# Local attention layers: the output projection folded into the value projection, on the chip

## The chip, the cores and the metric

The kernel runs on the 8 cores of one Trainium2 chip. Every core computes one element of the batch by itself, with the same program and the same weights; nothing is exchanged. The metric is the device time in microseconds of the slowest core. Before the change its median over 2 runs is 335.16 us (335.13 to 335.2).

## The reference

The input is `x`, 8 x 128 tokens x 128 features. Three stages follow, each of them on a layer norm of `x` and added to it.

1. Eight blocks of a linear attention with a 512-wide feed-forward part (called blocks here).
2. One gated attention with exponential decay over 4 heads, with a second input.
3. Six local layers, each an attention with 16 heads of 64 and a gated feed-forward part. This is the attention, shortened:

```python
qkv = x @ Wqkv                        # 128 -> 3 * 1024
q, k, v = split(qkv, 3)               # 16 heads of 64
q, k = l2norm(q) * qs, l2norm(k) * ks
q = q * cos * scale + rotate_half(q) * sin * scale     # k likewise, with 1 / scale
attn = softmax(where(mask, -max, q @ k.T * 8))         # a window of 32 back
out = attn @ v                        # per head, 128 x 64
x = out.reshape(n, 1024) @ Wo + x     # 1024 -> 128
```

So a head h contributes `attn_h @ (x @ Wv_h) @ Wo_h`, where `Wv_h` is 128 x 64 and `Wo_h` is 64 x 128. This equals `attn_h @ (x @ (Wv_h @ Wo_h))`, with a product of weights of 128 x 128 that does not depend on the input.

## The kernel before

Every engine has its own stream of instructions, written by hand in the order in which it executes; semaphores carry the dependences. No scheduler reorders anything. Weights come from memory on SyncE's queue, in the order in which the program issues them; those of the local layers (`w3`, 2.58 MB each) go into three buffers, of which one is refilled when the layer that used it is done.

All arithmetic is fp32. In the trace each fp32 matmul appears as two records (two weight loads and two matmuls), and a transpose as one.

A local layer treats its 16 heads in four quads of four. On TensorE: projections of queries and keys of a quad (256 + 256 columns in one PSUM bank), two projections of the values (512 columns, 8 heads each), then per quad a transpose of the rotated queries and keys (`turn_qk`) and the scores, four matmuls that use half of the array's rows each. VectorE multiplies the queries and keys by tables of cosine and sine (`rotate`, products `a` and `b`), sums squares for their norms, adds, and takes row maxima (`maxima`). GpSimd computes inverse norms by a power and does the rotation of the first two quads. ScalarE squares, copies banks to SBUF (`fetch_qk`, `fetch_v`, `fetch_p`) and takes the exponentials (`exps`). Then, per quad, VectorE normalises the softmax weights (`normalise_p`), TensorE transposes them (`turn_p`) and multiplies them with the values (`weigh`). The weighing of a head gives 64 rows, so two heads of a pair go to the lower and the upper half of a bank's partitions. VectorE (`fetch_o`, three quads) or ScalarE (the last) copies the result to SBUF, and TensorE multiplies it with `Wo`, two pairs of heads per quad (`project_out`), accumulating in bank 0, which a matmul with the identity has filled with the residual `xa`. Then both engines read bank 0 (`xms`, `xmid`), and the feed-forward part follows.

`keep_clock(n, bank)` issues n bf16 matmuls with the identity whose results nobody reads (fillers, line 228). They stand where TensorE would wait, and their numbers are in the `FILL_` tables.

In a block there are three such places: ahead of the projection that ends the attention (8 fillers, waiting for `vv`), and ahead of the transposes of the two norms (7 each, waiting for `xn`).

Of the kernel before, what the change touches and what calls it, by code (L numbers as in the profile page):

```python
# [36 lines left out]
FILL_TURN = {('qk', 1): 0, ('p', 2): 1}  # L37
FILL_S = [2, 2, 2, 2]
FILL_AV = [2, 0, 0, 0]
# [17 lines left out]
W_QK, W_VV, W_O3, W_G3, W_D3 = 0, 2 * INNER, 3 * INNER, 3 * INNER + PAIRS * D, 3 * INNER + PAIRS * D + 2 * DI  # L57
# [3 lines left out]
V_BANKS = [6, 7]  # L61
S_BANKS = [(4, 5), (6, 7)]
O_BANKS = [1, 5]
KQ_BANKS = [1, 4]
X_BANK = 1
SLOTS = 3
# [38 lines left out]
def program(nc, A):  # L105
    ctx = ExitStack()
    with ctx:
# [53 lines left out]

        w3 = [sb(f"w3_{i}", [128, W3_COLS]) for i in range(SLOTS)]
        xs, xa, xms, xmid, xnf = (sb(n, [128, S]) for n in ("xs", "xa", "xms", "xmid", "xnf"))
        sq3 = [sb(f"sq3_{i}", [128, 8, DH]) for i in range(2)]
        a3 = [sb(f"a3_{i}", [128, 8, DH]) for i in range(QUADS)]
        b3 = [sb(f"b3_{i}", [128, 8, DH]) for i in range(QUADS)]
# [9 lines left out]
        v3 = sb("v3", [128, HEADS, DH])  # L176
        ot3 = sb("ot3", [128, PAIRS, S])
        gl3, uu3 = sb("gl3", [128, 3, S]), sb("uu3", [128, 3, S])

        o_ps = [ps[b][:, 0:256].rearrange("p (j s) -> p j s", j=2) for b in O_BANKS]  # L180
# [5 lines left out]
        def _(sp):  # L186
# [16 lines left out]
            for n in range(LAYERS):  # L203
                if n >= SLOTS:
                    sp.wait_ge(sem("f3_ps"), n - SLOTS + 1)
                sp.dma_start(w3[n % SLOTS][:, :], A["w3"][n]).then_inc(sem(f"w3_in{n}"), 16)
# [11 lines left out]
        def _(pe):  # L218
# [22 lines left out]

            def attn_block(n):
# [10 lines left out]
                keep_clock(FILL_V if n else FILL_V0, 6)  # L253
# [4 lines left out]
                keep_clock(FILL_LN, 6)  # L258
                turn_norm(ln_block(n, 0))
                row_bias(ps[3][:, 0:D], R_BLOCK + RB * n + D)  # L260
                pe.wait_ge(sem("x1_ready"), n + 1)
# [11 lines left out]
                keep_clock(FILL_LN, 6)  # L273
# [10 lines left out]

            keep_clock(FILL_BACK, 6)
# [52 lines left out]
            def queries_keys(l, t):  # L338
# [8 lines left out]
                if t >= 2:  # L347
                    pe.wait_ge(sem("ab_ready"), 2 * (QUADS * l + t - 1))
# [3 lines left out]
            def values(l):  # L352

                for b, half in zip(V_BANKS, range(2)):
                    at = W_VV + 512 * half
                    pe.matmul(ps[b][:, :], xs[:, :], w3[l % SLOTS][:, at:at + 512], start=True, stop=True)\  # L356
                        .then_inc(sem("v3_ps"), 1)

            def turning(l, key, parts, ready, count):
# [3 lines left out]
                keep_clock(FILL_TURN.get(key, 0), 2 + m % 2)  # L363
# [9 lines left out]
            def scores(l, t):  # L373

                if t >= 2:
                    pe.wait_ge(sem("exp_sb"), QUADS * l + t - 1)
# [16 lines left out]
            def weigh(l, t):  # L393

                if t >= 2:
                    pe.wait_ge(sem("o_sb"), (QUADS - 1) * l + t - 1)
                keep_clock(FILL_AV[t], O_BANKS[t % 2])
                pe.wait_ge(sem("turn_sb"), NT * l + turn_at["p", t] + 1)
                for j in range(2):
                    for p in range(2):  # L400
                        m = pe.matmul(ps[O_BANKS[t % 2]][64 * p:64 * p + 64, S * j:S * j + S], v3[:, 4 * t + 2 * j + p, :],  # L401
                                      pt3[t % 2][:, 2 * j + p, :], start=True, stop=True, skip_group_check=True)
                m.then_inc(sem("av_ps"), 1)

            def project_out(l, t):

                if t < QUADS - 1:
                    pe.wait_ge(sem("o_sb"), (QUADS - 1) * l + t + 1)
                else:
                    pe.wait_ge(sem("o_last_sb"), l + 1)  # L410
                for j in range(2 * t, 2 * t + 2):
                    m = pe.matmul(ps[0][:, 0:S], w3[l % SLOTS][:, W_O3 + D * j:W_O3 + D * j + D], ot3[:, j, :],  # L412
                                  start=False, stop=(j == PAIRS - 1))
                if t == QUADS - 1:
                    m.then_inc(sem("m_ps"), 1)

            def layer(l):
# [7 lines left out]
                values(l)  # L425
                queries_keys(l, 2)
                queries_keys(l, 3)
                turn_qk(l, 0)
                scores(l, 0)
                pe.wait_ge(sem("v_sb"), 2 * l + 2)  # L430
                turn_qk(l, 1)
                scores(l, 1)
# [7 lines left out]
                turn_p(l, 0)  # L440
                weigh(l, 0)
                turn_p(l, 1)
                project_out(l, 0)
# [4 lines left out]
                project_out(l, 1)  # L448
                weigh(l, 3)
                project_out(l, 2)  # L450
                project_out(l, 3)
# [36 lines left out]
        def _(act):  # L488
# [6 lines left out]

            def attn_block(n):
# [5 lines left out]
                act.activation(act1[:, :], ps[3][:, 0:D], ACT.Gelu_apprx_tanh).then_inc(sem("act_sb"), 1)  # L502
                for c, b in enumerate((6, 7, 0, 1)):
# [5 lines left out]
                fetch_table(ACT.Exp)  # L509

# [29 lines left out]
            def squares(l, t):  # L540
# [7 lines left out]
                act.activation(sq3[t % 2][:, :, :], ps[(t + 1) % 2][:, :].rearrange("p (h e) -> p h e", e=DH), ACT.Square)\  # L548
# [74 lines left out]
        def _(dve):  # L623
# [138 lines left out]
            def rotate(l, t):  # L762

                if t == 0:
                    for bank, h, m, ready, at in ((KQ_BANKS[0], K_HEADS, 1, "k0_sq_sb", l + 1),
# [4 lines left out]
                        for i, dst in enumerate((a3, b3)):  # L770
                            ins = dve.tensor_tensor(dst[0][:, h, :], ps[bank][:, 0:256].rearrange("p (h e) -> p h e", e=DH),
                                                    tabs[:, l, i, m, :].unsqueeze(1).to_broadcast([128, 4, DH]), ALU.mult)
                            if m == 0:
                                ins.then_inc(sem("ab_ready"), 1)
# [257 lines left out]
```

## Time and profile before

| | |
|---|---|
| median of the runs | 335.16 us |
| profiled execution | 335.05 us |
| its span, slowest core (6) | 333.3 us |
| spans of all cores | 321.9 to 333.3 us |
| TensorE busy | 292.8 us, 88% |
| VectorE busy | 188.2 us, 56% |
| ScalarE busy | 168.2 us, 50% |
| GpSimd busy | 99.5 us, 30% |
| blocks, one | 13.4 us |
| local layers, one | 33.3 us |

The profile is that of one execution and of its slowest core. Busy TensorE includes the fillers, 102.4 us of records in all, so its share does not say that it bounds. The time outside the span (1.75 us here) is what lies before the first and after the last instruction.

### The profile page before, as it was taken

The numbers are of one execution on the slowest core, as the hardware profiler recorded it, in microseconds if no ns is written. First come the engines' busy times: TensorE is split into PE (matmuls) and PEld (weight loads), VectorE is DVE, ScalarE is ACT, GpSimd is POOL, SyncE is SP. The second block draws the span as 40 slices with busy tenths as digits, with TensorE's granted clock in tenths as the row PEclk, the third lists the DMA queues.
The fourth block names the chain that finished last, engine by engine and source line by source line (L and its number), as shares of the span: only waits on it lengthen the run. The fifth ranks groups of instructions, "written<-read, shape, count | busy, mean of one in ns | idle before, by whom it ended". The sixth has DMA issues, their size and how long they took to land.

```text
span 333.3 us, 4667 instructions; the slowest of 8 cores (321.9 to 333.3 us)
## 1 busy us (share of the span) xinstructions
PE 292.8 (88%) x1634; PEld 177.3 (53%) x1634; DVE 188.2 (56%) x551; ACT 168.2 (50%) x448; POOL 99.5 (30%) x149
## 2 busy tenths in 40 slices
PE   3997787887878788899998999899989998999796
PEld 2455354453553443457645764576457645664564
DVE  1544535536446335785378537853785378538753
ACT  1253334432533341476556655665566556655762
POOL 1010210120101101690069006900690069007800
PEclk9999999999999997988888888888888888889999
DMA  7999992000000000000081008100710000000000
GB/s 134 313 342 297 336 332 97 0 0 0 2 1 0 0 2 0 0 3 1 1 250 69 0 2 253 66 1 0 245 75 0 2 0 0 2 1 2 1 2 8
DMA packets 3769, 23.65 MB, mean 71 GB/s; under 512 B 801, under 2 KB 1697, under 8 KB 2977
## 3 DMA queue, kind: packets, MB, share of 16 engines
q1 hardware_dynamic: 3746, 23.36, 22.0%
q8 instruction: 13, 0.21, 0.3%
q14 instruction: 10, 0.08, 0.1%
HBM read 23.29 MB, written 0.07 MB: 70 GB/s over the span
## 4 chain that ended last, share of the span: by engine, by line
PE 48%; DVE 22%; POOL 10%; issue 9%; ACT 9%; DMA 1%; SPq 0%; POOLq 0%; DVEq 0%; ACTq 0%
PE ps L228 8%; PE ps L366 5%; PE ps L401 4%; PE ps L412 4%; POOL inv L905 3%; POOL ln_r L874 3%; ACT cc L570 3%; PE ps L471 3%; PE ps L349 3%; PE ps L356 3%; PE ps L263 2%; PE ps L222 2%; DVE xn L634 2%; PE ps L268 2%; DVE rden L663 2%
## 5 line engine op out<-in xcount | busy, mean ns | idle before, releaser
L228 PE MATMUL ps<-ident_h 128*128 128x512 bf16 x353 | 102.4, 413 | 0.6
L874 POOL TENSOR_TENSOR ln_r<-ln_v,minus_half 128x1 f32<-128x1 f32 x25 | 13.6, 544 | 175.7 <-DVE ln_v L632 175.7
L228 PEld LDWEIGHTS ps<-ident_h 128*128 128x128 bf16 x353 | 34.8, 105 | 31.3 <-issue 8.0
L905 POOL TENSOR_TENSOR inv<-ss,minus_half 128x4 f32<-128x4 f32 x42 | 44.0, 1064 | 1.0
L494 ACT ACT_TABLE_LOAD x29 | 37.2, 1283 | 1.2 <-PEq L1024 0.7
L505 ACT ACTIVATE hh<-ps,par 128x128 f32<-128x128 f32 x32 | 9.1, 368 | 28.2 <-PE ps L263 28.2
L366 PE MATMUL ps<-cst,a 128*128 128x128 f32 x96 | 16.9, 305 | 6.8 <-DVE a L793 5.4
L222 PE MATMUL ps<-cst,xn 128*128 128x128 f32 x25 | 8.6, 342 | 15.0 <-DVE xn L634 14.7
L349 PE MATMUL ps<-w,xs 128*128 128x512 f32 x36 | 20.6, 676 | 1.2 <-DVE b L780 1.2
L806 DVE TENSOR_REDUCE mx<-ps 128x2 f32<-128x256 f32 x48 | 18.0, 417 | 6.0 <-PE ps L386 6.0
L670 DVE TENSOR_TENSOR yy<-act,ps 128x128 f32<-128x128 f32 x16 | 4.6, 288 | 28.4 <-ACT act L508 20.9
L561 ACT ACTIVATE qkt<-ps 128x512 f32<-128x512 f32 x24 | 14.3, 597 | 12.1 <-PE ps L366 11.4
L580 ACT ACTIVATE pt<-ps 128x512 f32<-128x512 f32 x24 | 14.4, 600 | 11.0 <-PE ps L366 10.9
L386 PE MATMUL ps<-qkt 64*128 64x128 f32 x192 | 19.4, 327 | 0.1
L366 PEld LDWEIGHTS ps<-cst,a 128*128 128x128 f32 x96 | 11.7, 151 | 13.8 <-issue 13.2
L401 PE MATMUL ps<-pt,v 128*64 128x128 f32 x192 | 17.7, 312 | 1.1 <-ACT pt L580 1.1
L222 PEld LDWEIGHTS ps<-cst,xn 128*128 128x128 f32 x25 | 3.6, 143 | 27.1 <-DVE xn L634 22.3
L412 PE MATMUL ps<-ot,w 128*128 128x128 f32 x96 | 17.8, 325 | 0.0
L386 PEld LDWEIGHTS ps<-qkt 64*128 64x128 f32 x192 | 14.3, 211 | 6.2 <-ACT qkt L561 4.9
L499 ACT ACTIVATE ekq<-mkq 128x128 f32<-128x128 f32 x16 | 4.1, 301 | 26.4 <-DVE mkq L648 26.4
L548 ACT ACTIVATE sq<-ps 128x512 f32<-128x512 f32 x18 | 10.8, 597 | 10.2 <-PE ps L349 10.2
L412 PEld LDWEIGHTS ps<-ot,w 128*128 128x128 f32 x96 | 14.0, 214 | 3.2 <-issue 2.4
(188 smaller groups left out, 563.5 us busy)
## 6 DMA issues: line engine op xcount, KB each, us to landing
w<-in_w_dram SPq DMA_DIRECT2D x6, 2581.0 KB, 16.3
w<-in_w_dram SPq DMA_DIRECT2D x7, 768.0 KB, 14.4
w<-in_w_dram SPq DMA_DIRECT2D x1, 576.0 KB, 6.8
qks<-in_qk_scale_dram SPq DMA_DIRECT2D x1, 384.0 KB, 19.2
cst<-in_consts_dram SPq DMA_DIRECT2D x1, 320.0 KB, 7.1
w<-in_w_dram SPq DMA_DIRECT2D x1, 192.0 KB, 3.8
tok<-in_x_dram SPq DMA_DIRECT2D x1, 64.0 KB, 2.2
cst<-in_consts_dram SPq DMA_DIRECT2D x1, 64.0 KB, 3.0
```

What stands on the lines that cost most here:

```text
L222: pe.transpose(ps[5][:, 0:S], xn[:, :], ident).then_inc(sem("xnt_ps"), 1)
L228: pe.matmul(ps[bank][:, :].rearrange("p (h t) -> p h t", h=4), ident_h[:, :], ident_h[:, :].unsqueeze(1).to_broadcast([128, 4, 128]), star ...
L349: pe.matmul(ps[(t + 1) % 2][:, :], xs[:, :], w3[l % SLOTS][:, W_QK + 512 * t:W_QK + 512 * t + 512], start=True, stop=True).then_inc(sem("q ...
L366: t = pe.transpose(ps[2 + m % 2][:, 128 * c:128 * c + 128], part, ident)
L386: m = pe.matmul(ps[S_BANKS[t % 2][p]][:, S * j:S * j + S], qkt[t % 2][f, j, :], qkt[t % 2][f, 2 + j, :], start=False, stop=True, skip_grou ...
L401: m = pe.matmul(ps[O_BANKS[t % 2]][64 * p:64 * p + 64, S * j:S * j + S], v3[:, 4 * t + 2 * j + p, :], pt3[t % 2][:, 2 * j + p, :], start=T ...
L412: m = pe.matmul(ps[0][:, 0:S], w3[l % SLOTS][:, W_O3 + D * j:W_O3 + D * j + D], ot3[:, j, :], start=False, stop=(j == PAIRS - 1))
L494: act.activation(scratch[:, fetched[0]:fetched[0] + 1], scratch[:, 0:1], func)
L580: act.activation(pt3[t % 2][:, :, :], ps[2 + m % 2][:, :].rearrange("p (h s) -> p h s", h=4), ACT.Copy)\
L806: st.mark(dve.tensor_reduce(mx3[t][:, p, :], scores, AX.X, ALU.max))
L874: pool.tensor_tensor(ln_r[:, :], ln_v[:, :], minus_half[:, :], ALU.pow).then_inc(sem("ln_rstd"), 1)
L905: pool.tensor_tensor(inv3[t][:, h], ss3[t][:, h], minus_half[:, :].to_broadcast([128, 4]), ALU.pow)\
```

## The change

The products of each head's `Wv` and `Wo` are computed on the chip, in blocks 4 to 7, in the places of the fillers: twelve folds of 8 heads (two per layer), each of eight matmuls over 64 rows, into two banks, which ScalarE copies to `wvo` (6 x 16 x 128 columns). The weights for it come as `wf`, 1.0 MB per layer, two buffers; `w3` shrinks to 1.56 MB and has two buffers.

In a local layer the value projections become four of 512 columns (4 heads of 128 features each, `values(l, t)`), ScalarE copies each of them (`fetch_v`, four instead of two), `weigh` multiplies 128-wide values and accumulates all 16 heads in bank 0 on top of the residual, and `project_out`, `fetch_o` and the copy `ot3` are gone. The projection of the third quad (t = 2) stands ahead of the values and waits for the products of quad 0's keys alone (`k0_ab_ready`). `turn_p(l, 1)` now stands ahead of `weigh(l, 0)`. The fillers ahead of the scores of quads 0 and 1, of the first weighing and of the third turning are gone. Several small tiles move into the buffers of `w1` and `wf`, which are free by then.

The first half of layer 1 on TensorE, before; `w_1` are the layer's weights, L349 and L356 project queries with keys and the values, L366 transposes, L379 writes the mask, L386 the scores:

```order
L342 MATMUL ps<-w_1,xs 128x256
L344 MATMUL ps<-w_1,xs 128x256
L349 MATMUL ps<-w_1,xs 128x512
L356 MATMUL ps<-w_1,xs 128x512 x2
L349 MATMUL ps<-w_1,xs 128x512 x2
L366 MATMUL ps<-cst,a_0 128x128 x4
L228 MATMUL ps<-ident_h 128x512 x2
L379 MATMUL ps<-winmask_h,ident_h 128x256 x2
L386 MATMUL ps<-qkt 128x128 x4
L366 MATMUL ps<-cst,a_1 128x128 x4
L228 MATMUL ps<-ident_h 128x512 x2
```

The same place after the change; L386 now projects queries with keys, L396 the values, L405 transposes, L420 is the mask and L427 the scores:

```order
L377 MATMUL ps<-w_1,xs 128x256
L379 MATMUL ps<-w_1,xs 128x256
L386 MATMUL ps<-w_1,xs 128x512 x2
L396 MATMUL ps<-wvo,xs 128x512 x2
L386 MATMUL ps<-w_1,xs 128x512
L405 MATMUL ps<-cst,wf 128x128 x4
L396 MATMUL ps<-wvo,xs 128x512
L420 MATMUL ps<-winmask_h,ident_h 128x256 x2
L427 MATMUL ps<-qkt 128x128 x4
L405 MATMUL ps<-cst,wf 128x128 x4
L396 MATMUL ps<-wvo,xs 128x512
```

The third quad's projection moved ahead of the values, and a value projection stands ahead of the first and of the second scores, where fillers stood.

The end of the attention of layer 1 on TensorE, before; L401 weighs (64 columns wide), L412 projects with `Wo`:

```order
L439 MATMUL ps<-xa,cst 128x128
L366 MATMUL ps<-cst,dd 128x128 x4
L228 MATMUL ps<-ident_h 128x512 x2
L401 MATMUL ps<-pt_0,v 64x128 x4
L366 MATMUL ps<-cst,cc 128x128 x4
L412 MATMUL ps<-ot,w_1 128x128 x2
L228 MATMUL ps<-ident_h 128x512
L366 MATMUL ps<-cst,ct 128x128 x4
L401 MATMUL ps<-pt_1,v 64x128 x4
L366 MATMUL ps<-cst,p_3 128x128 x4
L401 MATMUL ps<-pt_0,v 64x128 x4
L412 MATMUL ps<-ot,w_1 128x128 x2
```

After it a fourth L401 and a last L412 x4 follow. The same place after the change, complete; L441 weighs, with the values in a tile that shares the buffer of `w1`:

```order
L469 MATMUL ps<-xa,cst 128x128
L405 MATMUL ps<-cst,dd 128x128 x4
L405 MATMUL ps<-cst,cc 128x128 x4
L441 MATMUL ps<-pt_0,w 128x128 x4
L405 MATMUL ps<-cst,ct 128x128 x4
L441 MATMUL ps<-pt_1,w 128x128 x4
L405 MATMUL ps<-cst,p_3 128x128 x4
L441 MATMUL ps<-pt_0,w 128x128 x4
L441 MATMUL ps<-pt_1,w 128x128 x4
```

The projections and fillers are gone, the weighings are as wide as the array, and the second turning stands ahead of the first weighing.

ScalarE in the middle of layer 1 after the change; L592 copies values, L600 queries and keys, L609 are the exponentials of a quad, L619 copies softmax weights:

```order
L592 ACTIVATE w<-ps 128x512 x2
L587 ACTIVATE w<-ps 128x512
L600 ACTIVATE qkt<-ps 128x512
L592 ACTIVATE w<-ps 128x512
L600 ACTIVATE qkt<-ps 128x512
L609 ACTIVATE dd,rs_0<-ps,off_0,inv_0 128x128 x4
L592 ACTIVATE w<-ps 128x512
L600 ACTIVATE qkt<-ps 128x512
L609 ACTIVATE cc,rs_1<-ps,off_1,inv_1 128x128 x4
```

Before, no copy of values stood behind the squares of the third quad: the two L592 inside this stretch, ahead of the second quad's fetch and behind the first exponentials, are new.

The core of the diff:

```diff
-FILL_TURN = {('qk', 1): 0, ('p', 2): 1}
-FILL_S = [2, 2, 2, 2]
-FILL_AV = [2, 0, 0, 0]
+FILL_FOLD = 2
+FILL_S = [0, 0, 2, 2]
...
-V_BANKS = [6, 7]
+V_BANKS = [6, 7, 6, 1]
...
-SLOTS = 3
+SLOTS = 2
+FOLD_FROM, FOLD_SLOTS, FOLD_BANKS = 4, 2, [(6, 7), (0, 2), (6, 7)]
...
+            for n in range(FOLD_SLOTS):
+                sp.dma_start(wf[n][:, :], A["wf"][n]).then_inc(sem(f"wf_in{n}"), 16)
+            for n in range(SLOTS):
+                sp.dma_start(w3[n][:, :], A["w3"][n]).then_inc(sem(f"w3_in{n}"), 16)
+            for n in range(FOLD_SLOTS, LAYERS):
+                sp.wait_ge(sem("fold_ps"), 2 * (n - FOLD_SLOTS + 1))
+                sp.dma_start(wf[n % FOLD_SLOTS][:, :], A["wf"][n]).then_inc(sem(f"wf_in{n}"), 16)
...
+            def fold(n, slot, fill):
+                if n < FOLD_FROM:
+                    keep_clock(fill, 5)
+                    return
+                u = 3 * (n - FOLD_FROM) + slot
+                l, g = u // 2, u % 2
+                if slot != 1 and u > 0:
+                    pe.wait_ge(sem("fold_sb"), 2 * u)
+                pe.wait_ge(sem(f"wf_in{l}"), 16)
+                for j in range(4):
+                    for p in range(2):
+                        f = slice(64 * p, 64 * p + 64)
+                        at = D * (4 * g + j)
+                        m = pe.matmul(ps[FOLD_BANKS[slot][p]][:, D * j:D * j + D], wf[l % FOLD_SLOTS][f, F_V + at:F_V + at + D],
+                                      wf[l % FOLD_SLOTS][f, F_O + at:F_O + at + D], start=True, stop=True,
+                                      skip_group_check=True)
+                m.then_inc(sem("fold_ps"), 1)
+                keep_clock(FILL_FOLD, 5)
...
+            def values(l, t):
+                if t == 2:
+                    pe.wait_ge(sem("v_sb"), QUADS * l + 1)
+                if t == 3:
+                    pe.wait_ge(sem("ab_ready"), 2 * (QUADS * l + 3))
+                pe.matmul(ps[V_BANKS[t]][:, :], xs[:, :], wvo[:, l, 4 * t:4 * t + 4, :].rearrange("p h f -> p (h f)"),
+                          start=True, stop=True).then_inc(sem("v3_ps"), 1)
...
             def weigh(l, t):
-                if t >= 2:
-                    pe.wait_ge(sem("o_sb"), (QUADS - 1) * l + t - 1)
-                keep_clock(FILL_AV[t], O_BANKS[t % 2])
                 pe.wait_ge(sem("turn_sb"), NT * l + turn_at["p", t] + 1)
-                for j in range(2):
-                    for p in range(2):
-                        m = pe.matmul(ps[O_BANKS[t % 2]][64 * p:64 * p + 64, S * j:S * j + S], v3[:, 4 * t + 2 * j + p, :],
-                                      pt3[t % 2][:, 2 * j + p, :], start=True, stop=True, skip_group_check=True)
+                if t == QUADS - 1:
+                    pe.wait_ge(sem("v_sb"), QUADS * (l + 1))
+                for i in range(4):
+                    m = pe.matmul(ps[0][:, 0:S], v3[:, 4 * t + i, :], pt3[t % 2][:, i, :], start=False,
+                                  stop=(t == QUADS - 1 and i == 3))
                 m.then_inc(sem("av_ps"), 1)
-            def project_out(l, t):
...
+            def fetch_fold(n, slot):
+                if n < FOLD_FROM:
+                    return
+                u = 3 * (n - FOLD_FROM) + slot
+                l, g = u // 2, u % 2
+                act.wait_ge(sem("fold_ps"), u + 1)
+                for p, b in enumerate(FOLD_BANKS[slot]):
+                    act.activation(wvo[:, l, 8 * g + p:8 * g + 8:2, :], ps[b][:, :].rearrange("p (j f) -> p j f", j=4), ACT.Copy)\
+                        .then_inc(sem("fold_sb"), 1)
```

## Rows read from the trace of the kernel before

**Rows 1.** Cores: us from first to last instruction, mean granted clock.

```profile
core 4: 321.9 us, clock 1.000
...
core 6: 333.3 us, clock 0.905
```

**Rows 2.** Windows, core 6: stretch, us, busy per engine, PEclk, DMA share, GB/s.

```profile
200.00:234.00 34.00, 32.53 (x186) 19.95 (x184) 21.63 (x56) 20.80 (x59) 13.87 (x18) 0.81 0.25 78
300.00:334.00 34.00, 27.93 (x184) 17.40 (x182) 21.24 (x55) 18.82 (x56) 13.41 (x18) 0.99 0.01 3
```

**Rows 3.** Source line 614, core 6: ns min/median/max, first and last start.

```profile
L614 ACT ACTIVATE xs<-ps,par x5: 347/363/363, 166.7 to 300.0; 64x128 f32<-64x128 f32 x5
```

**Rows 4.** Timeline, TensorE, core 6, first half: start, us, instruction [idle before].

```profile
204.85 2.28 PE L349 MATMUL ps<-w,xs 128*128 128x512 f32 x4
206.95 0.70 PE L366 MATMUL ps<-cst,a 128*128 128x128 f32 x4
207.48 0.70 PE L228 MATMUL ps<-ident_h 128*128 128x512 bf16 x2
208.00 0.44 PE L379 MATMUL ps<-winmask_h,ident_h 128*128 128x256 bf16 x2
208.37 0.83 PE L386 MATMUL ps<-qkt 64*128 64x128 f32 x8
```

**Rows 5.** Timeline, VectorE, core 6, same layer.

```profile
202.47 0.41 DVE L771 TENSOR_TENSOR b<-ps,tabs 128x256 f32<-128x256 f32 x1
...
206.74 0.69 DVE L778 TENSOR_REDUCE ss<-sq 128x8 f32<-128x512 f32 x1 [1.08 <-ACT sq L548]
...
210.33 0.74 DVE L806 TENSOR_REDUCE mx<-ps 128x2 f32<-128x256 f32 x2
...
218.70 0.69 DVE L817 TENSOR_TENSOR cc<-cc,ri 128x512 f32<-128x512 f32 x1
```

**Rows 6.** Timeline, ScalarE, core 6, same layer.

```profile
211.38 0.46 ACT L570 ACTIVATE dd<-ps,off,inv 128x128 f32<-128x128 f32 x1 [0.69 <-DVE off L809]
...
213.38 0.60 ACT L561 ACTIVATE qkt<-ps 128x512 f32<-128x512 f32 x1
213.87 0.45 ACT L570 ACTIVATE cc<-ps,off,inv 128x128 f32<-128x128 f32 x1
```

**Rows 7.** Timeline, GpSimd, core 6, same layer.

```profile
209.37 3.44 POOL L905 TENSOR_TENSOR inv<-ss,minus_half 128x4 f32<-128x4 f32 x3
```

**Rows 8.** Timeline, core 6, the layer's tail, TensorE and ScalarE's reading.

```profile
219.89 0.75 PE L366 MATMUL ps<-cst,cc 128*128 128x128 f32 x4
...
220.49 0.82 PE L412 MATMUL ps<-ot,w 128*128 128x128 f32 x4
...
221.14 0.43 PE L228 MATMUL ps<-ident_h 128*128 128x512 bf16 x1
...
222.03 0.76 PE L401 MATMUL ps<-pt,v 128*64 128x128 f32 x8
...
222.72 0.75 PE L366 MATMUL ps<-cst,p 128*128 128x128 f32 x4
...
223.39 0.75 PE L401 MATMUL ps<-pt,v 128*64 128x128 f32 x8
...
225.52 1.38 PE L412 MATMUL ps<-ot,w 128*128 128x128 f32 x8
...
226.72 0.70 PE L228 MATMUL ps<-ident_h 128*128 128x512 bf16 x2
226.93 0.27 ACT L605 ACTIVATE xms<-ps 64x128 f32<-64x128 f32 x1 [0.91 <-PE ps L412]
```

**Rows 9.** Timeline, TensorE, core 6, a block: ends of two stretches of fillers.

```profile
101.57 0.33 PE L222 MATMUL ps<-cst,xn 128*128 128x128 f32 x1 [0.30 <-DVE xn L634]
...
106.49 0.49 PE L257 MATMUL ps<-w,vv 128*128 128x128 f32 x2 [0.74 <-DVE vv L665]
```

**Rows 10.** Timeline, ScalarE, core 6, the start of a block.

```profile
103.67 0.51 ACT L499 ACTIVATE ekq<-mkq 128x128 f32<-128x128 f32 x2 [2.82 <-DVE mkq L648]
```

More of the change, by code:

```diff
@@ L252, in attn_block @@
                 row_bias(ps[3][:, 0:D], R_BLOCK + RB * n)
-                keep_clock(FILL_V if n else FILL_V0, 6)
+                fold(n, 0, FILL_V if n else FILL_V0)
                 if n == 0:
@@ L272, in attn_block @@
                     column_biases(n + 1)
-                keep_clock(FILL_LN, 6)
+                fold(n, 2, FILL_LN)
                 turn_norm(ln_block(n, 1))
@@ L346, in queries_keys @@
                     return
-                if t >= 2:
-                    pe.wait_ge(sem("ab_ready"), 2 * (QUADS * l + t - 1))
+                if t == 2:
+                    pe.wait_ge(sem("k0_ab_ready"), l + 1)
+                if t == 3:
+                    pe.wait_ge(sem("ab_ready"), 2 * (QUADS * l + 2))
                 pe.matmul(ps[(t + 1) % 2][:, :], xs[:, :], w3[l % SLOTS][:, W_QK + 512 * t:W_QK + 512 * t + 512],
                           start=True, stop=True).then_inc(sem("qk_ps"), 1)
[L352 to L357, printed above, removed]
+            def values(l, t):
+                if t == 2:
+                    pe.wait_ge(sem("v_sb"), QUADS * l + 1)
+                if t == 3:
+                    pe.wait_ge(sem("ab_ready"), 2 * (QUADS * l + 3))
+                pe.matmul(ps[V_BANKS[t]][:, :], xs[:, :], wvo[:, l, 4 * t:4 * t + 4, :].rearrange("p h f -> p (h f)"),
+                          start=True, stop=True).then_inc(sem("v3_ps"), 1)
             def turning(l, key, parts, ready, count):
@@ L424, in layer @@
                 queries_keys(l, 1)
-                values(l)
                 queries_keys(l, 2)
+                values(l, 0)
+                values(l, 1)
                 queries_keys(l, 3)
                 turn_qk(l, 0)
+                values(l, 2)
                 scores(l, 0)
-                pe.wait_ge(sem("v_sb"), 2 * l + 2)
                 turn_qk(l, 1)
+                values(l, 3)
                 scores(l, 1)
@@ L1009, in laid_out @@
     return {
-        "consts": constants(), "w1": w1, "par1": par1, "w3": w3, "par3": par3, "rows": rows[None, :],
+        "consts": constants(), "w1": w1, "par1": par1, "w3": w3, "wf": wf, "par3": par3, "rows": rows[None, :],
         "qk_scale": np.concatenate([f["q_scale"], f["k_scale"]], 1),
```

81 lines of the change are left out of this document (36 added, 45 removed).

## The prediction

> **What bounds the kernel now.** I read the cores first. Core 6 is the slowest, 333.3 us, and core 4, running the same program, takes 321.9 us [rows 1]. The windows say why: in the local layers core 6 is granted 0.81 of TensorE's clock, and 0.99 after 300 us [rows 2]; core 4 keeps 1.000 all through [rows 1]. A layer is counted by ScalarE's write of `xs` that ends it: four periods in 133.3 us, 33.3 each on core 6 [rows 3]. Core 4 saves 11.4 us, 2.3 for each of the five layers at the low clock. Six layers are 200 us of the span, and everything below is worked out in one of them, 200.06 to 233.4 us on core 6.
>
> In its first half no engine bounds alone. VectorE sits idle 1.08 us until the squares of the third quad arrive, and takes up its first maxima at 210.33 [rows 5]. GpSimd's inverse norms run without a gap from 209.37 to 212.81 [rows 7]. From 211.38 the exponentials with the fetches between them keep ScalarE full [rows 6]. In the tail, from the turning of the second quad's weights at 219.89 to the reading of the residual's bank at 226.93, TensorE's blocks follow each other without a wait of any size [rows 8]: TensorE bounds it.
>
> **Unit costs, from rows.** A 512-column fp32 record takes 0.525 us (four from 204.85 to 206.95) [rows 4], so a projection of 512 columns (two records) 1.05. Four transposes take 0.53 when what follows uses the whole array (206.95 to 207.48) [rows 4], 0.13 each; but four take 0.67 where they stand between half-width weighings (222.72 to 223.39), and eight half-width weighing records 0.69 (222.03 to 222.72) [rows 8]. Output projections: four records take 0.65 (220.49 to 221.14), eight take 1.20 (225.52 to 226.72) [rows 8]; so four more cost 0.55, 0.1375 each, and 0.10 is paid once on entering. A fetch on ScalarE costs 0.49 of its queue (213.38 to 213.87) [rows 6].
>
> **The tail.** Removed: eight output projections, three copies on VectorE and one on ScalarE, and a filler at 221.14; two more fillers stood ahead of the tail, under the wait for the first fetch. Changed: sixteen weighings become full width, two records each, all into the residual's bank. New tail: 12 transposes x 0.13 = 1.56; 32 records x 0.1375 = 4.40; entering 0.10; and 0.21 from the last slot to ScalarE's reading (226.72 to 226.93): 6.27 us. Before: 226.93 - 219.89 = 7.04. Gain **0.77 us per layer**. The slots of multiplications stay 32 (before, 32 half-width records side by side in 16 of them, and 16 of the projections); what goes is the filler, 0.26, and the change between half-width and whole-array work, seven or eight times in the tail, each a part of the 0.67 against 0.53.
> The Trainium skill, TensorEngine Tiling (Array Packing), Key Properties, says that changing the tiling mode drains TensorE; by that sentence the saving is real, and the trace agrees by the 0.67 against 0.53 [rows 4, 8]. The same page, Theoretical Speedup, gives operands of at most 64 columns up to twofold by tiling, which speaks against giving up the half-width form; what that would cost is rival A.
>
> **The first half.** The third quad's projection now waits only for quad 0's key products, which VectorE ends at 202.88 (202.47 + 0.41) [rows 5]. With about 0.1 for the exposed start its two records leave TensorE free at 204.09. Two value projections follow (206.19), then the fourth quad's (207.24; its bank was read by 205.66, where VectorE's idle time began [rows 5]), four transposes (207.76), the third value projection (208.81), and masks and the change to half rows 0.37 (208.00 to 208.37) [rows 4]: scores start at 209.18 and take 0.83 [rows 4], so they can be read at 210.05. VectorE's side: squares of quad 3 end near 208.05, and a rotation takes 1.79 (206.74 to 210.33 is two) [rows 5]: 209.9. First maxima therefore at 210.08 instead of 210.33, a gain of 0.25 from the earlier projection, far less than the 1.08 of idle time, since two value projections still stand ahead of quad 3 and a third now ahead of the scores. ScalarE must first fetch quad 1, turned behind the scores (readable 210.72, done 211.23): exponentials start at 211.23 instead of 211.38 [rows 6], 0.15 earlier. GpSimd's first norm ends near 210.5 [rows 7] and does not hold them; by that floor the gain could not have passed about 0.4.
> Then the fourth value fetch stands in ScalarE's full stretch: +0.49. Net **+0.34** at the second exponentials, carried on to the third and fourth, and to the second quad's normalised weights: 219.39 (218.70 + 0.69) [rows 5] becomes 219.73. TensorE takes them at once (219.78), where before it was busy weighing quad 0 until 219.89 [rows 8]: **-0.11**. The weighing of quad 0 now stands behind this turning, and the weights of quad 1, fetched behind the last exponentials (by 221.84), are needed at 222.0: close, but it holds. The fillers removed ahead of the first two scores were under waits for fetches; value projections fill those places now.
> Per layer: -0.77 - 0.11 = -0.88 us. At the full clock the records shorten and the work on the other engines stays; I take the same. Six layers: **-5.3 us**.
>
> **The blocks.** Twelve folds of eight half-row matmuls and two fillers replace eight or seven fillers in blocks 4 to 7. A score block of four such matmuls is 0.83 at the low clock [rows 4], so a fold is at most 1.66, some 1.3 at the clock of the blocks, plus 0.43: 1.75, against 1.5 for seven fillers and 1.7 for eight. In the first slot TensorE idles 0.74 before its wait ends [rows 9]: hidden, and the second is alike. In the third slot only 0.30 is left after the fillers [rows 9], and the fold is 0.1 to 0.4 longer than seven of them: 0 to 0.2 per block, I take 0.1, **+0.4** in all. ScalarE's two copies per fold, 0.6 each, lie where it idles; the tightest is the 2.82 us before the next block's exponentials [rows 10], and without that cover these would be late by up to 1.2. The weights move in smaller pieces: 1.0 MB for a fold, a block of some 13 us ahead, then 1.56 MB a layer ahead; I cost them at nothing.
>
> **Sum.** Profiled execution 335.05 (span 333.3 and 1.75 around it; the median of the runs, 335.16, is 0.1 above): 335.05 - 5.3 + 0.4 = **330.1 us**, 1.5% below. About 2% is what a measurement can tell from no change: 328.4 and 341.9.
>
> **Rivals.**
> *A, full width costs twice half width.* If a quad's weighing goes from 0.69 to 1.38 [rows 8], by its wider weights or by changes of mode that stay, the tail is 7.4: -0.88 becomes +0.24, and the time 336.9. Against it: the projections, of the same form, took 0.55 for four records, so 1.10 for eight. The twofold gain of the Trainium skill's page above would give this time. Chance 0.08.
> *B, the values' projections fall on the path (the other side).* Two of 1.05 us stand ahead of the first and second scores. In my walk the first scores beat VectorE's old time by only 0.25. If both are exposed, up to 2.1 is added: -0.88 + 2.1 = +1.2 per layer, 342.8; with one, +0.2, 336.5. It decides from the point where the first scores can be read only after 210.33. Chance 0.10, of which 0.04 slower by over 2%.
> *C, the low clock for longer.* Identity fillers are replaced by fp32 work, in the blocks too. If blocks 4 to 7 and the last layer also ran at 0.81: 2.3 for the layer and, TensorE being a third of a block's chain, some 0.6 a block: +5, 335. For it: the clock fell once the layers' work began. Chance 0.08.
> *D, the clock stays up.* Core 4 shows it: 321.9 + 1.75 - 4.9 = 318.8. The mix of work hardly changes; chance 0.08. The Trainium skill, TensorE: Matmul & The Clock Gate, Part 1, names a limiter at 13/16 (0.8125) that takes a whole die; the value agrees with 0.81, yet cores 4 and 6 of one die differ [rows 1].
>
> **Numbers.** My case has the rest, 0.66, its own range 327 to 333; about 0.15 of it lies below 328.4, where the overlaps come out better than walked. Faster by over 2%: 0.15 + 0.08 = 0.23; slower: 0.04; within: 0.73. The range 326.5 to 336.5 holds my case, C and the lower part of B; D, A and the upper end of B are left out.
>
> **What would show it.** A layer of 32.4 us on the slow cores and 0.9 less than before on a fast one; first maxima 10.0 us after the layer's start, not 10.3; exponentials of quad 1 some 0.3 later than now; a tail from the second turning to the reading of the residual near 6.3, weighings of 1.1 a quad without gaps; blocks as long as before. I am wrong if weighings take 1.3 or more, if VectorE waits for the first scores past 10.3, if the fetch of quad 1's weights comes after TensorE wants it, or if the granted clock changes.

## The result, and the profile after

The changed kernel takes **319.29 us** (median of 11 runs, 318.96 to 319.76) against 335.16 us (10 runs, 334.52 to 335.52): ratio 0.952, 95% interval 0.9504 to 0.9536, 4.8% faster. I had forecast 330.1 us and a range of 326.5 to 336.5, so the prediction was wrong, by 10.8 us and outside its range. What happened is rival D, at 318.8 us, to which I gave 0.08.

The cores after, as in [rows 1]:

```profile
core 0: 316.1 us, clock 0.994
...
core 4: 317.0 us, clock 1.000
```

In the kernel before, the slowest core took 333.3 us at a mean clock of 0.905 and core 4 took 321.9 at 1.000. In the profiled execution after, no core is slow and none is below 0.994. It took 318.88 us around a span of 317.1 (core 2), against 335.05 around 333.3. The spans show two parts of these 16.2 us: 11.4 from slow core to undisturbed core of the same kernel (333.3 to 321.9), and 4.9 between undisturbed cores of the two kernels (321.9 to 317.0).

The windows of the local layers show the first part. Columns: stretch, us, busy time of the engines, granted clock, DMA share and GB/s. The kernel before, core 0:

```profile
140.00:298.00 158.00, 151.22 (x889) 94.93 (x887) 99.26 (x257) 96.90 (x277) 64.61 (x84) 0.81 0.16 51
300.00:315.00 15.00, 12.75 (x72) 7.03 (x72) 12.87 (x30) 10.05 (x30) 12.84 (x17) 1.00 0.01 2
```

After, core 2:

```profile
140.00:298.00 158.00, 140.70 (x858) 89.37 (x857) 106.34 (x270) 109.23 (x306) 74.46 (x101) 1.00 0.12 41
```

The clock of 0.81 answers to [rows 2]; after, it is 1.00 where it was 0.81.

The second part is the layer itself. The write of `xs` that ends a layer, on core 4 of before and then of after (columns: duration in ns, first and last start):

```profile
L614 ACT ACTIVATE xs<-ps,par x5: 346/347/348, 164.8 to 288.7; 64x128 f32<-64x128 f32 x5
```

```profile
L653 ACT ACTIVATE xs<-ps,par x5: 347/347/348, 164.4 to 284.7; 64x128 f32<-64x128 f32 x5
```

Four periods fell from 123.9 to 120.3 us, so a layer from 30.97 to 30.07: **-0.90** where I had written -0.88. Six of them make -5.4. The blocks of the folds became a little longer (feed-forward matmuls of two neighbouring blocks, TensorE; before, core 4, then after, core 2):

```profile
69.60 1.16 PE L263 MATMUL ps<-x,w 128*128 128x128 f32 x8
...
83.03 1.16 PE L263 MATMUL ps<-x,w 128*128 128x128 f32 x8
```

```profile
69.92 1.13 PE L297 MATMUL ps<-x,w 128*128 128x128 f32 x8 [0.18 <-DVE x L679]
...
72.67 1.16 PE L268 MATMUL ps<-wf 64*128 64x128 f32 x16
...
83.41 1.13 PE L297 MATMUL ps<-x,w 128*128 128x128 f32 x8 [0.18 <-DVE x L679]
```

13.43 us became 13.49: +0.06 a block, where I took +0.1. A fold (L268) takes 1.16 us.

**Inside a layer at the full clock.** Core 4 of before; columns: start, us, instruction, idle before it and its releaser:

```profile
195.76 0.35 ACT L614 ACTIVATE xs<-ps,par 64x128 f32<-64x128 f32 x1
...
204.99 0.74 DVE L806 TENSOR_REDUCE mx<-ps 128x2 f32<-128x256 f32 x2
...
206.14 0.46 ACT L570 ACTIVATE dd<-ps,off,inv 128x128 f32<-128x128 f32 x1
...
208.65 0.45 ACT L570 ACTIVATE cc<-ps,off,inv 128x128 f32<-128x128 f32 x1
...
214.17 0.66 PE L366 MATMUL ps<-cst,cc 128*128 128x128 f32 x4
...
220.46 0.27 ACT L605 ACTIVATE xms<-ps 64x128 f32<-64x128 f32 x1 [0.80 <-PE ps L412]
```

Core 4 of after, the same points; these rows answer to [rows 5, 6, 8]:

```profile
194.46 0.35 ACT L653 ACTIVATE xs<-ps,par 64x128 f32<-64x128 f32 x1
...
203.54 0.74 DVE L843 TENSOR_REDUCE mx<-ps 128x2 f32<-128x256 f32 x2
...
204.67 0.16 DVE L846 SCALAR_TENSOR_TENSOR off<-mx,inv 128x4 f32<-128x4 f32 x1 [0.39 <-POOL inv L939]
204.87 0.46 ACT L609 ACTIVATE dd<-ps,off,inv 128x128 f32<-128x128 f32 x1
...
207.58 0.48 ACT L609 ACTIVATE cc<-ps,off,inv 128x128 f32<-128x128 f32 x1
...
213.02 0.63 PE L405 MATMUL ps<-cst,cc 128*128 128x128 f32 x4 [1.17 <-DVE cc L854]
...
218.26 0.27 ACT L644 ACTIVATE xms<-ps 64x128 f32<-64x128 f32 x1 [1.25 <-PE ps L441]
```

Counted from each layer's start, in us:

| | before | after | change |
|---|---|---|---|
| first maxima | 9.23 | 9.08 | -0.15 |
| first exponentials | 10.38 | 10.41 | +0.03 |
| second exponentials | 12.89 | 13.12 | +0.23 |
| turning of quad 1's weights | 18.41 | 18.56 | +0.15 |
| from there to the reading of the residual | 6.29 | 5.24 | -1.05 |

The gain of the layer is all in its tail, where the forecast had 0.77 of its 0.88. This leaves the larger part: why does the clock stay up?

### The profile page after: what moved, and what is told of

It is laid out like the page before. It is cut to its first block, busy times and chain, and to the rows that moved or that the text cites. A ratio compares the mean times of both kernels' runs of the same rounds, so it can differ in the third digit from the quotient of the medians.

```text
span 317.1 us, 4718 instructions; the slowest of 8 cores (316.1 to 317.1 us)
## 1 busy us (share of the span) xinstructions
PE 265.2 (84%) x1648; PEld 169.0 (53%) x1648; DVE 181.3 (57%) x533; ACT 182.5 (58%) x478; POOL 97.7 (31%) x149
## 4 chain that ended last, share of the span: by engine, by line
PE 30%; DVE 22%; POOL 20%; ACT 15%; issue 10%; DMA 1%; SPq 0%; POOLq 0%; DVEq 0%; ACTq 0%
PE ps L441 6%; POOL inv L939 5%; POOL wf L960 5%; PE ps L238 4%; POOL ln_r L908 4%; ACT cc L609 3%; DVE xn L673 3%; ACT dd L609 3%; PE ps L297 3%; PE ps L405 2%; PE ps L232 2%; POOL wf L964 2%; PE ps L302 2%; ACT L520 2%; POOL inv L949 2%
## 5 line engine op out<-in xcount | busy, mean ns | idle before, releaser
L238 PE MATMUL ps<-ident_h 128*128 128x512 bf16 x247 | 68.2, 393 | 2.8 <-ACT cc L609 2.2
L939 POOL TENSOR_TENSOR inv<-ss,minus_half 128x4 f32<-128x4 f32 x42 | 42.1, 1020 | 1.0
L238 PEld LDWEIGHTS ps<-ident_h 128*128 128x128 bf16 x247 | 22.2, 102 | 24.0 <-ACT cc L609 3.6
L441 PE MATMUL ps<-pt,w 128*128 128x128 f32 x192 | 25.2, 279 | 0.0
L396 PE MATMUL ps<-wvo,xs 128*128 128x512 f32 x48 | 23.6, 593 | 0.0
L441 PEld LDWEIGHTS ps<-pt,w 128*128 128x128 f32 x192 | 23.2, 191 | 0.3
L821 DVE TENSOR_TENSOR wf<-ps,tabs 128x512 f32<-128x512 f32 x36 | 23.0, 680 | 0.0
L386 PE MATMUL ps<-w,xs 128*128 128x512 f32 x36 | 19.6, 627 | 2.0 <-DVE wf L810 2.0
L619 ACT ACTIVATE pt<-ps 128x512 f32<-128x512 f32 x24 | 14.4, 601 | 7.5 <-PE ps L405 7.5
L600 ACT ACTIVATE qkt<-ps 128x512 f32<-128x512 f32 x24 | 14.6, 609 | 7.0 <-PE ps L405 7.0
L405 PE MATMUL ps<-cst,wf 128*128 128x128 f32 x96 | 15.1, 279 | 4.0 <-DVE wf L834 2.2
L427 PE MATMUL ps<-qkt 64*128 64x128 f32 x192 | 17.2, 297 | 0.9
L587 ACT ACTIVATE w<-ps 128x512 f32<-128x512 f32 x18 | 10.7, 597 | 10.7 <-PE ps L386 10.7
L592 ACT ACTIVATE w<-ps 128x512 f32<-128x512 f32 x24 | 14.4, 598 | 4.4 <-PE ps L396 4.4
```

The lines of the kernel that those rows point to most:

```text
L238: pe.matmul(ps[bank][:, :].rearrange("p (h t) -> p h t", h=4), ident_h[:, :], ident_h[:, :].unsqueeze(1).to_broadcast([128, 4, 128]), star ...
L386: pe.matmul(ps[(t + 1) % 2][:, :], xs[:, :], w3[l % SLOTS][:, W_QK + 512 * t:W_QK + 512 * t + 512], start=True, stop=True).then_inc(sem("q ...
L396: pe.matmul(ps[V_BANKS[t]][:, :], xs[:, :], wvo[:, l, 4 * t:4 * t + 4, :].rearrange("p h f -> p (h f)"), start=True, stop=True).then_inc(s ...
L405: t = pe.transpose(ps[2 + m % 2][:, 128 * c:128 * c + 128], part, ident)
L441: m = pe.matmul(ps[0][:, 0:S], v3[:, 4 * t + i, :], pt3[t % 2][:, i, :], start=False, stop=(t == QUADS - 1 and i == 3))
L821: dve.tensor_tensor(dst[t][:, :, :].rearrange("p (c h) e -> p c h e", c=2), bank, tabs[:, l, i, :, :].unsqueeze(2).to_broadcast([128, 2, 4 ...
```

## The experiments

**Where the clock falls.** The rows around the start of layer 0 are the place to look. TensorE on core 0 of the kernel before:

```profile
133.68 0.67 PE L342 MATMUL ps<-w,xs 128*128 128x256 f32 x2 [0.48 <-DVE xs L758]
134.19 0.60 PE L344 MATMUL ps<-w,xs 128*128 128x256 f32 x2
134.62 1.02 PE L349 MATMUL ps<-w,xs 128*128 128x512 f32 x2
135.48 1.88 PE L356 MATMUL ps<-w,xs 128*128 128x512 f32 x4
137.20 1.02 PE L349 MATMUL ps<-w,xs 128*128 128x512 f32 x2
138.87 1.34 PE L349 MATMUL ps<-w,xs 128*128 128x512 f32 x2 [0.66 <-DVE b L780]
```

The last pair on core 4 of the same kernel, which kept its clock, and then the window of core 0 in which the lower clock is first granted throughout:

```profile
139.32 1.12 PE L349 MATMUL ps<-w,xs 128*128 128x512 f32 x2 [0.66 <-DVE b L780]
```

```profile
139.00:140.00 1.00, 1.00 (x2) 0.37 (x3) 1.00 (x2) 0.00 (x0) 0.92 (x3) 0.81 0.00 0
```

Core 2 of the changed kernel:

```profile
134.74 0.67 PE L377 MATMUL ps<-w,xs 128*128 128x256 f32 x2 [0.48 <-DVE xs L797]
...
135.68 1.02 PE L386 MATMUL ps<-w,xs 128*128 128x512 f32 x2
137.16 1.13 PE L386 MATMUL ps<-w,xs 128*128 128x512 f32 x2 [0.46 <-DVE wf L810]
138.12 1.88 PE L396 MATMUL ps<-wvo,xs 128*128 128x512 f32 x4
...
141.33 1.02 PE L396 MATMUL ps<-wvo,xs 128*128 128x512 f32 x2
```

Before, projections run from 133.68 to 138.2 without a gap, some 4.5 us, and the pair behind them, at 138.87, is the first slow one: 1.34 us, where core 4 took 1.12 for the same pair behind the same wait. After, the wait of the third quad's projection for quad 0's key products puts a gap of 0.46 us into the run. What follows this gap is not short: projections, transposes and values, all fp32, go on from 137.16 to the mask at 142.19, 5.0 us without another gap. The change also took out fillers, put other work in their place and changed the data that is multiplied, so the gap was one suspect of several.

**Runs 1 to 4: the fillers.** First I suspected the fillers that the change removes (theory L: the seven of a local layer; B: those of blocks 4 to 7), against the form of the layer's own work (M).

Run 1 takes seven fillers out of each layer of the kernel before:

```
-FILL_TURN = {('qk', 1): 0, ('p', 2): 1}
-FILL_S = [2, 2, 2, 2]
-FILL_AV = [2, 0, 0, 0]
+FILL_TURN = {}
+FILL_S = [0, 0, 2, 2]
+FILL_AV = [0, 0, 0, 0]
```

> The kernel before without the seven fillers per local layer that the change also drops (two ahead of the scores of quads 0 and 1 each, two ahead of the first weighing, one ahead of the third turning); all else as before. Theory L (the fillers of the local layers hold the granted clock down): clock 1.00 on all cores, layers of 31.0 us, minus up to 0.26 for the one filler in the tail, 322 to 324 us. Theory B (the fillers of blocks 4 to 7, ahead of the layers): clock stays 0.81 on six cores, 333.5 to 335.2 us. Theory M (the form of the layers' own work, weighings and projections): as B, 333.5 to 335.2 us.

Measured: 339.43 us (338.31 to 339.5) against 335.37. Core 3's window:

```profile
140.00:298.00 158.00, 143.55 (x837) 91.38 (x838) 99.46 (x255) 96.14 (x274) 65.86 (x86) 0.80 0.15 51
```

The clock falls as before, 0.80 in the mean. Theory L is out. The time is some 4 us above what any of the theories allowed, and a window of core 6 shows what came on top:

```profile
181.00:183.00 2.00, 2.00 (x13) 1.71 (x14) 0.79 (x3) 1.10 (x6) 1.47 (x2) 0.50 0.00 0
```

Without these fillers the clock drops to half for short stretches inside the layers (again at 215 to 217 us). So the fillers have a use of their own.

Run 2 leaves two fillers in each place of blocks 4 to 7 of the kernel before (one of the three edits):

```
-                keep_clock(FILL_LN, 6)
+                keep_clock(2 if n >= 4 else FILL_LN, 6)
```

> The kernel before with two fillers instead of eight or seven in each place of blocks 4 to 7 and nothing in their stead; local layers as before. Theory B: clock 1.00 in the layers, 322 to 326 us (the blocks may meet the half clock for lack of work, up to 2 us). Theories L and M: 0.81 in the layers, 335 to 337 us.

Measured: 348.07 us (338.82 to 349.16). Core 1 of the profiled execution (338.82 us):

```profile
70.00:125.00 55.00, 42.99 (x148) 29.04 (x148) 20.40 (x70) 18.71 (x42) 5.74 (x12) 0.54 0.00 0
140.00:298.00 158.00, 139.37 (x908) 85.11 (x908) 107.37 (x292) 98.19 (x282) 67.95 (x91) 1.00 0.14 51
```

The pair behind the unbroken run of layer 0 on the same core:

```profile
154.45 1.12 PE L349 MATMUL ps<-w,xs 128*128 128x512 f32 x2 [0.66 <-DVE b L780]
```

With fewer fillers the blocks ran near half clock, and this execution then kept 1.00 in its layers. In the four others pairs of cores had mean clocks of 0.816 to 0.862, below the 0.903 to 0.923 of the cores with slow blocks alone, so there the second fall probably came on top; these executions have no trace. The run doesn't confirm B, and it costs more than it saves. But its profiled execution matters for what follows: the projections of layer 0 ran unbroken as before (149.25 to 153.8 us on core 1), the pair behind them took the 1.12 of the full clock, and none of the eight cores fell.

Runs 3 and 4 put fillers back into the changed kernel: the seven of a local layer (run 3), and seven behind each fold instead of two (run 4, `FILL_FOLD = 7`).

> The changed kernel with the seven fillers per local layer put back (two ahead of the scores of quads 0 and 1, two ahead of the first weighing, one ahead of the third turning). Theory L: the granted clock falls to 0.81 in the local layers, 330 to 334 us. Theories B and M: clock stays 1.00; the fillers ahead of the scores now stand behind value projections and cost at most 0.3 us a layer, 319 to 322 us.

> The changed kernel with seven instead of two fillers behind each of the twelve folds, so that blocks 4 to 7 issue more TensorE work than the kernel before. They no longer fit in the slack: about 1.1 us per fold minus the slack of 0 to 0.7, 0.4 to 1.1 each, 12 folds: 324 to 332 us if the clock stays 1.00 (theories L and M). Theory B: the clock falls to 0.81 in blocks or layers, and the layers take 2.3 us more, 336 us or more.

Measured: run 3 took 322.88, 323.04 and 323.82 us, ratio 0.9638 (0.9608 to 0.9668), and in a fourth execution 345.03; run 4 took 321.47, ratio 0.9587 (0.9568 to 0.9606). All cores of both profiled executions had 0.994 to 1.000. In the execution of 345.03 us, which has no trace, cores 0 to 3 had mean clocks of 0.857 to 0.872 and spans of 339.7 to 343.2 us; what happened there is open. In the other seven neither set of fillers brings the low clock back, and both cost: 3.8 us, 0.62 a layer, above the 322 us that I had allowed, and 2.2 us, 0.54 a block, less than the 324 us that I had expected at least. What was left was the layer's own work: its order, or its form and data.

**Runs 5 to 8: the gap.** Theory G says the unbroken run is what lets the clock fall, V that the other work or data is.

Run 5 adds to the kernel before a wait, and on VectorE the signal that it waits for, and nothing else:

```
                 queries_keys(l, 1)
+                pe.wait_ge(sem("k0_ab_ready"), l + 1)
                 values(l)
```

> The kernel before, with one wait added: in every layer TensorE waits until VectorE has the key products of quad 0 before it projects the values of the local heads. In the profiles of before, TensorE ran the projections of layer 0 (quads 0 and 1, two values, and the keys of quad 2) without a gap for 4.4 us, and 4.2 to 5.5 us after their start two or more pairs of cores fell to 0.8125; in the changed kernel the same stretch has a gap of some 0.6 us after quad 1. Theory G (the unbroken run is what makes the clock fall): no core shows 0.8125, the span is the 321.9 us of the core that kept its clock in before plus up to 0.6 us a layer, time 324 to 327 us. Theory V (what counts is what the layer does further on: the full-width projections with their additions, or the other weights): the clock falls as in before, time 335 to 339 us.

Measured: 327.13 us (326.78 to 327.42), ratio 0.9748 (0.9728 to 0.9768). Core 0:

```profile
140.00:298.00 158.00, 141.40 (x917) 86.16 (x917) 106.22 (x272) 101.42 (x287) 69.11 (x94) 1.00 0.14 51
```

**One wait more makes the kernel 2.5% faster.** The clock is 1.00, in every execution. The median of the spans is 324.4 us, 2.3 above cores 4 and 5 of before, so the wait costs some 0.4 a layer, and that is paid out of the 11.4.

Run 6 has the wait in layer 0 alone.

> As the kernel with the added wait, but the wait stands in layer 0 alone. Theory G, with the fall decided in layer 0 only: clock 1.00 all through, time 323 to 325 us. If the later layers need the gap too: the clock falls in a later layer, about 31 us later each, and is back by the end of its stretch of some 160 us, so time 330 to 336 us. Theory V: 335 to 337 us.

Measured: 325.10, 333.54, 336.02 and 324.93 us. In two executions no core fell; in the other two, one or two pairs did, with mean clocks of 0.905 to 0.945. So the wait in layer 0 alone is not enough. The falls were in executions without a trace, so in which layer they began is not shown. Up to layer 1 this program is that of run 5, in which no core fell in four executions, and that speaks for a later layer's opening.

Run 7 is the order of the change alone, with its wait for quad 0's key products, in the kernel before (ScalarE squares the third quad ahead of fetching the values, into a third buffer):

```
                 queries_keys(l, 1)
+                queries_keys(l, 2)
                 values(l)
-                queries_keys(l, 2)
```

> The kernel before with one part of the change alone: quad 2's projections stand ahead of the values of heads 0 and 1, as in the changed kernel, with the same wait for quad 0's key products; values, weighing and output projections stay in the old form. Theory G: no core falls to 0.8125, time 322 to 326 us, so that this part carries nearly the whole gain. Theory V: the clock falls as in before, time 334 to 338 us.

Measured: 325.01 us (324.38 to 325.05), ratio 0.9681 (0.9659 to 0.9702), 2.1 us below run 5: in this place the wait is cheaper, as the median span of 322.4 is within 0.4 of cores 4 and 5 of before. Core 2:

```profile
140.00:298.00 158.00, 142.31 (x930) 86.92 (x929) 108.19 (x276) 101.94 (x288) 70.02 (x95) 1.00 0.14 51
```

Run 8 undoes this order in the changed kernel, on ScalarE too, and leaves the folds, the wide weighings and the rest:

```
-                queries_keys(l, 2)
                 values(l, 0)
                 values(l, 1)
+                queries_keys(l, 2)
```

> The changed kernel with its order undone: the values of heads 0 and 1 are projected ahead of quad 2 again and right behind quad 1, without the wait between them; the rest of the change stays. Theory G: the clock of two or more pairs of cores falls to 0.8125 in layer 0, the layers of the slowest cores take some 33 us in place of 30, time 328 to 333 us (about my forecast of 330.1). Theory V: clock 1.00, time 318 to 321 us.

Measured: **330.37 us** (330.3 to 330.77), ratio 0.9847 (0.9828 to 0.9867), with six or eight cores at 0.90 to 0.93. Cores 3 and 6, the same window:

```profile
140.00:298.00 158.00, 150.48 (x809) 98.81 (x810) 97.14 (x249) 102.15 (x287) 66.33 (x87) 0.81 0.12 41
```

```profile
140.00:298.00 158.00, 139.68 (x858) 89.75 (x858) 106.46 (x270) 108.60 (x305) 74.43 (x101) 1.00 0.11 41
```

Theory G holds in both directions: the gap takes the fall away from the old kernel, and without it the new kernel has it. Core 6, which kept its clock, took 317.0 us, as long as the cores of the changed kernel. So, by this one core, the order is worth nothing by itself at the full clock; it is worth 11.1 us by the clock (330.37 - 319.29).

The unbroken run does not bring the fall each time, though. Cores 4 and 5 of before made it in six layers at 1.00, and so did all eight cores in the profiled execution of run 2. It stood ahead of every fall that was traced, and in runs 5 and 7 and after the change, without it, the fall stayed away; something else must come together with it, and that is open.

**Run 9: is it idleness that counts?** Three fillers fill the gap:

```
                 if t == 2:
+                    keep_clock(3, 5)
                     pe.wait_ge(sem("k0_ab_ready"), l + 1)
```

> The changed kernel with three fillers (identity products in bf16, 0.24 us each) between quad 1's projection and the wait for quad 0's key products, so that the gap of 0.6 us in every layer's opening run is filled with work of another kind. Theory G1 (what counts is that TensorE works without a gap, whatever it does): two or more pairs of cores fall to 0.8125 in layer 0, time 328 to 333 us. Theory G2 (what counts is an unbroken run of fp32 products; bf16 identity products are as good as a gap): clock 1.00, time 319.3 plus up to 0.15 a layer for a third filler that ends after the wait, 319 to 321 us.

Measured: 319.84 us (319.81 to 319.87), ratio 0.9524 (0.9496 to 0.9551), all cores at 0.994 to 1.000. Core 0, layer 0:

```profile
135.96 1.02 PE L387 MATMUL ps<-w,xs 128*128 128x512 f32 x2
136.81 0.81 PE L238 MATMUL ps<-ident_h 128*128 128x512 bf16 x3
137.46 1.10 PE L387 MATMUL ps<-w,xs 128*128 128x512 f32 x2
138.40 1.88 PE L397 MATMUL ps<-wvo,xs 128*128 128x512 f32 x4
```

TensorE no longer has a gap at all, and the clock stays. So it is not idleness that counts: three bf16 products with the identity break the run of fp32 projections as well (theory G2). Nor is it the length of the fp32 work alone, since behind the break it goes on for longer than the 4.5 us of before (5.0 after the change). What is shown is that a break in this place, some 1.9 us into the layer's opening, keeps the fall away; whether the place, the other engines' work beside it or the cores' common start makes the difference was not tested.

**Run 10: the fourth value fetch.** It moves from ScalarE to VectorE, into the idle time ahead of the fourth maxima:

```
                 normalise_p(l, 0)
+                dve.wait_ge(sem("v3_ps"), QUADS * (l + 1))
+                dve.tensor_copy(v3[:, 12:16, :], ps[V_BANKS[3]][:, :].rearrange("p (h f) -> p h f", h=4))\
+                    .then_inc(sem("v_sb"), 1)
                 maxima(l, 3)
```

> The changed kernel with the fourth value fetch moved from ScalarE, where it stands between the first and the second exponentials (0.60 us), to VectorE, ahead of the fourth maxima, where VectorE was idle for 0.68 us. Theory P (my term of +0.49 per layer is right: the fetch stands in ScalarE's full stretch and is carried to the tail): 0.4 to 0.6 us less per layer, time 316 to 317 us. Theory H (the second exponentials wait for VectorE's maxima and the third quad's fetch anyway, so the fetch is mostly hidden): 0 to 0.25 less per layer, time 317.8 to 319.3 us; if the copy on VectorE is longer than the idle time and pushes the fourth maxima, up to 0.2 more per layer, 320.5 us.

Measured: **318.22 us** (317.92 to 318.42), ratio 0.9475 (0.9452 to 0.9498), the best of all kernels here. Core 5, the source line of `xs`, and the copy in its new place in the timeline:

```profile
L652 ACT ACTIVATE xs<-ps,par x5: 346/347/347, 165.2 to 284.5; 64x128 f32<-64x128 f32 x5
```

```profile
210.62 0.68 DVE L871 COPY w<-ps 128x512 f32<-128x512 f32 x1
```

A layer takes 29.83 us, 0.24 less. So the fetch had cost about 0.24 on ScalarE, if the copy costs nothing in its new place, and not 0.49 (theory H): on core 5 the second exponentials start at 207.94, behind VectorE's offsets at 207.41 and the third quad's fetch at 207.44, for which they wait too.

**Run 11: no filler behind the folds** (`FILL_FOLD = 0`).

> The changed kernel with no filler behind the folds of blocks 4 to 7 (two before). With seven the time rose by 2.2 us, 0.55 a block, so five fillers of 0.24 us lay on the path in part. Theory P (what stands in the third slot is on the path): 0.1 to 0.5 us less a block, 317.3 to 318.9 us. Theory K (the folds leave enough idle time that TensorE's clock falls to half in blocks 4 to 7, as it did with two fillers a place in the kernel before): blocks 1 to 3 us longer each, 323 to 331 us.

Measured: 331.39 us (326.73 to 332.18), ratio to the kernel before 0.979 with a wide interval (0.953 to 1.005). Core 1:

```profile
70.00:125.00 55.00, 51.98 (x279) 43.76 (x281) 19.72 (x67) 27.90 (x60) 5.76 (x12) 0.51 0.22 75
```

Theory K: on core 1 the blocks ran at half clock, 0.51; on core 6 they had 0.78 in the mean. The two fillers behind each fold, 0.60 us a pair, are worth 12 us. What they cost was not measured apart; five more of them cost 0.18 a fold in run 4.

## Why the prediction was wrong, step by step

**The step that failed** is the granted clock, which my sum carried over from before: the layer of the slowest core stays at 0.81, so the gain is 0.88 out of 33.3. I had the other case as rival D and priced it at 318.8, 0.5 from what was measured. I gave it 0.08 because "the mix of work hardly changes", which asks the wrong question. The mix did not matter: with nearly the whole change in place but the old order, the time was 330.37, within 0.3 of my 330.1. What mattered was the position of one projection. I walked that move through three engines for 0.25 us of waiting, and did not ask what it does to the first 4.5 us of TensorE.

The trace of before held the question. Core 4 ran the same program at 1.000. The clock fell once, right after the first projections of layer 0, and was back at 300 us [rows 2], while layer 5 does the same work. A load that simply was too high would not let it come back there. So the fall was an event with a place, at the one spot where the change moved TensorE's work, and D deserved a much larger share; the range should have reached it.

**The rest, on like cores.**
- *The layer:* -0.88 forecast. At the full clock -0.90. At the low clock only run 8 has the new tail, with the first half in the old order. It gives four periods in 129.2 us on core 3, 32.3 each against 33.3, -1.0:

```profile
L653 ACT ACTIVATE xs<-ps,par x5: 362/362/363, 166.5 to 295.7; 64x128 f32<-64x128 f32 x5
```

- *The tail at the low clock:* 6.27 forecast, from 7.04. The timeline of the same core:

```profile
198.79 0.36 ACT L653 ACTIVATE xs<-ps,par 64x128 f32<-64x128 f32 x1
...
218.52 0.72 PE L405 MATMUL ps<-cst,cc 128*128 128x128 f32 x4 [1.02 <-DVE cc L854]
...
222.27 2.31 PE L441 MATMUL ps<-pt,w 128*128 128x128 f32 x16
224.41 0.70 PE L238 MATMUL ps<-ident_h 128*128 128x512 bf16 x2
224.62 0.27 ACT L644 ACTIVATE xms<-ps 64x128 f32<-64x128 f32 x1 [1.55 <-PE ps L441]
```

  6.10: sixteen weighing records take 2.14 (222.27 to 224.41), 0.134 each where I took 0.1375, and the 0.10 for entering is not paid. The tail begins 19.73 after the layer's start, before 19.83: -0.10 where I had -0.11, an agreement that the old order of run 8 makes weak.
- *The first half:* +0.23 at the second exponentials for my +0.34, near it only as a sum. The first maxima came 0.15 earlier instead of 0.25. The first exponentials came no earlier at the full clock (+0.03 for my -0.15), since GpSimd's norm held them (0.39 idle on `inv` L939); I had called that floor not reached. The fetch was worth 0.24, not 0.49. Two misses of opposite sign. Two slips of the walk change nothing by themselves: 202.88 + 0.1 + 1.05 is 204.03 and not 204.09, and 209.18 + 0.83 is 210.01 and not 210.05.
- *The tail's start at the full clock:* +0.15, not -0.11. I had "taken the same" for both clocks. TensorE at the full clock is ready sooner and waits for VectorE (1.17 <-DVE cc L854), while the shorter records made the tail's gain -1.05. Again two misses that cancel.
- *The blocks:* +0.06 each for +0.1.
- *Rival A* is out: a full-width weighing of a quad is 1.07 at the low clock (half of the 2.14), not 1.38. The tail gained 0.94 with as many slots as before, and the filler that went explains 0.26 of it. The Trainium skill, TensorEngine Tiling (Array Packing), Key Properties, says that a change of mode drains TensorE; the rest of the gain agrees with that, though no run here isolates it. *B* and *C* did not occur: VectorE did not take up its first maxima later, and no local layer ran at a lower clock than before.

## What to carry to other kernels

When cores running the same program have different granted clocks, look up in the trace where the clock falls and what TensorE did just ahead of it, before any sum is made over the slow core. If the change touches that place, the clock is a case of its own with a large share. On this kernel one added wait, or two groups of projections swapped, gave 8 to 10 us of 335, and the rewritten tail 5; and fillers that look superfluous may be what holds a stage at the full clock, as two of them behind each fold did.

## What the runs showed of the hardware

- The granted clock took three levels: 1.00 (2.4 GHz), 0.50 (1.2 GHz) and, between them, 0.81. In the profiled executions of before, of run 1 and of run 8 the 0.81 began 4.1 to 5.5 us after the first projection of layer 0, behind an unbroken run of some 4.4 us of fp32 projections. The same run was made at 1.00, and not followed by it, on cores 4 and 5 of before, 0 and 1 of run 1, 6 and 7 of run 8, and on all eight of run 2.
- A break of about 0.5 us in that run in every layer, idle or filled with bf16 identity products, went with clocks of 0.984 or more in all 8 executions of runs 5 and 7, all 11 of the changed kernel, all 12 of runs 4, 9 and 10, and three of the four of run 3; the fourth had four cores at 0.857 to 0.872 and is unexplained. With the break in layer 0 alone (run 6) cores fell in two executions of four.
- Where it was traced, the 0.81 lasted until 297 to 299 us on each core that it took, some 160 us, in the old layers and in the new ones; the other cores had 0.99 to 1.00 in this time. What ends it is not shown.
- It took cores in pairs (0 and 1, 2 and 3, 4 and 5, 6 and 7), other pairs in other executions. The Trainium skill, TensorE: Matmul & The Clock Gate, Part 1, says that the 13/16 limiter takes the whole die and holds while the load lasts. The level agrees with 0.81; the reach and the duration do not: in run 8 core 6 ran at 1.00, with cores 4 and 5 of its own die at mean clocks of 0.909 and 0.908, and the last layer had 1.00 under the same load.
- What in the run counts (its place, its data, how many cores start it together, what the other engines do) is not settled, nor why some pairs are spared.
